# A Mamba-2 layer on one core: decay differences from a six-row product, decay exponentials made once and spread by DMA

## The diff under test

For the decay difference, the three parts of a head's sums and three rows of ones form six rows (`csl`), and three rows of minus ones and the three parts form six others (`csr`); one narrow product per chunk of these gives the difference with its sign turned as before. The two heads of a unit lie at partitions 0 and 32, in two buffers by turns, loaded per unit from `cs_dram` (four small loads, after the unit before last has used the buffer). The exponentials of all sums are made once in the setup and written to `ecs_dram`; `eb` is loaded per unit by two loads that repeat a head's row over 64 partitions. The products of `broadcast(4)` and `broadcast(5)` and ScalarE's exponentials behind them are gone, and the copies to `csg` and the tables `sel` and `nsel` too.

```diff
...
@@
         sq = sb("sq", [P, L])
         yt = sb("yt", [P, L])
         ssq = sb("ssq", [P, L])
-        csg = sb("csg", [SELK, L], BF16)
+        csl = sb("csl", [HEADROWS + CSK, 2, L], BF16)
+        csr = sb("csr", [HEADROWS + CSK, 2, L], BF16)
         hp = sb("hp", [P, 3, NCH, HPG])
         identf = sb("identf", [P, P])
         identb = sb("identb", [P, P], BF16)
         tri = sb("tri", [P, P])
-        sel = sb("sel", [SELK, HPG, HD], BF16)
-        nsel = sb("nsel", [SELK, HPG, 1], BF16)
         ones = sb("ones", [P, 1])
         eps = sb("eps", [P, 1])
         sd = sb("sd", [P, NCH])
@@
         raw_in, rawo_in, par_in = sem("raw_in"), sem("rawo_in"), sem("par_in")
         bcraw_in, bcpar_in = sem("bcraw_in"), sem("bcpar_in")
-        csg_in, hp_in, hpc_in = sem("csg_in"), sem("hp_in"), sem("hpc_in")
+        cs_in = [sem("cs0_in"), sem("cs1_in")]
+        hp_in, hpc_in = sem("hp_in"), sem("hpc_in")
         w_hi = sem("w_hi")
         wsplit = event("wsplit", 1, -1)
@@
         xtr = event("xtr")
         xs_f, xd_f = event("xs_f"), event("xd_f")
-        pc_full = event("pc_full", 6)
+        pc_full = event("pc_full", 4)
         relu = event("relu", 4)
         expd = event("expd", 4)
-        ebd = event("ebd", 2)
+        eb_in = event("eb_in", 32)
         glm = event("glm", 4)
         states = event("states")
         scan = event("scan", NCH - 1)
...
@@
                 for dst, src in ((dtb, a["dt_bias"].unsqueeze(0).broadcast_to([P, NH])),
                                  (alog, a["A_log"].unsqueeze(0).broadcast_to([P, NH])),
                                  (tri[:], a["tri"]), (e127, a["e127"]), (identf[:], a["identf"]),
-                                 (identb[:], a["identb"]), (sel[:], a["sel"]), (nsel[:], a["nsel"])):
+                                 (identb[:], a["identb"])):
                     sp.dma_start(dst, src).then_inc(cin, 16)
                 load_bc(0, 0)
@@
             def load_group(g):
                 n = UPG * g - 1
-                sp.wait_ge(pc_full.sem, pc_full.at(n))
-                sp.dma_start(csg[:], cs_dram[g]).then_inc(csg_in, 16)
                 sp.wait_ge(xs_f.sem, xs_f.at(n))
                 sp.wait_ge(xd_f.sem, xd_f.at(n))
                 sp.dma_start(hp[:, 0:2], hp_dram[g, :, 0:2]).then_inc(hp_in, 16)
                 sp.wait_ge(scan.sem, scan.at(n))
                 sp.dma_start(hp[:, 2], hp_dram[g, :, 2]).then_inc(hpc_in, 16)
+
+            def load_cs(g, v):
+
+                for head in range(2):
+                    r, h = head * HEADROWS, 2 * v + head
+                    src = cs_dram[g].rearrange("(s h) t -> h s t", h=HPG)[h]
+                    sp.dma_start(csl[r:r + SPLITS, v % 2], src).then_inc(cs_in[v % 2], 16)
+                    sp.dma_start(csr[r + SPLITS:r + CSK, v % 2], src).then_inc(cs_in[v % 2], 16)
             def step(g, v, prologue=False, first=False, last=False):
@@
                     sp.wait_ge(s_act, SETUP_ACT)
                     for i in range(SPLITS):
-                        sp.dma_start(csg[i * HPG:(i + 1) * HPG, :],
-                                     csp[0:HPG, i, :]).then_inc(csg_in, 16)
+                        sp.dma_start(cs_dram[:, i * HPG:(i + 1) * HPG, :],
+                                     csp[:, i, :]).then_inc(s_cs, 16)
+                    sp.dma_start(ecs_dram.rearrange("g h t -> (g h) t"), sq[:]).then_inc(s_cs, 16)
                     sp.dma_start(hp[:, 0:2], hpx[:, 0, 0:2]).then_inc(hp_in, 16)
                     sp.dma_start(hp[:, 2], hpx[:, 0, 2]).then_inc(hpc_in, 16)
                     sp.dma_start(hp_dram[:, :, 0:3].rearrange("g p k c h -> p g (k c h)"),
                                  hpx.rearrange("p g k c h -> p g (k c h)")).then_inc(s_hp, 16)
-                    for i in range(SPLITS):
-                        sp.dma_start(cs_dram[:, i * HPG:(i + 1) * HPG, :],
-                                     csp[:, i, :]).then_inc(s_hp, 16)
+                    sp.wait_ge(s_pool, 5)
+                    sp.wait_ge(s_cs, 16 * (SPLITS + 1))
+                    load_cs(0, 0)
+                    load_cs(0, 1)
                     return
                 if v == 0 and not first:
                     load_group(g)
                 if first and v == UPG - 1:
-                    sp.wait_ge(s_hp, 16 * (1 + SPLITS))
+                    sp.wait_ge(s_hp, 16)
                 if v in (0, 3) and not last:
                     load_bc(g + 1, (0, 3).index(v))
                 if not (last and v >= UPG - 2):
@@
                 if not (first and v == 0):
                     sp.wait_ge(wo_lo.sem, wo_lo.at(n - 1))
                 sp.dma_start(rawo[:], wo_w[n]).then_inc(rawo_in, 16)
+                if not (first and v == 0):
+                    sp.wait_ge(y_sum.sem, y_sum.at(n - 1))
+                for head in range(2):
+                    sp.dma_start(eb[head * HD:(head + 1) * HD], ecs_dram[g, 2 * v + head].unsqueeze(0)
+                                 .broadcast_to([HD, L])).then_inc(eb_in.sem, 16)
+                if not (last and v >= UPG - 2):
+
+                    sp.wait_ge(pc_full.sem, pc_full.at(n))
+                    if v < UPG - 2:
+                        load_cs(g, v + 2)
+                    else:
+                        load_cs(g + 1, v + 2 - UPG)
                 if not (last and v >= UPG - 2):
                     sp.wait_ge(conv.sem, conv.at(n, 0))
@@
                 def broadcast(i):
-                    b, half = i % 2, (i // 2 if i < 4 else i % 2)
-                    if v == 0 and i == 0:
-                        pe.wait_ge(csg_in, 16 * (g + SPLITS))
+                    b, half = i % 2, i // 2
+                    if i == 0:
+                        pe.wait_ge(cs_in[v % 2], 16 * 4 * ((UPG // 2) * g + v // 2 + 1))
                     if i >= 2:
                         pe.wait_ge(glm.sem, glm.at(n, i - 2))
                     elif not (first and v == 0):
-                        pe.wait_ge(ebd.sem, ebd.at(n - 1, i))
-                    h = 2 * v + i % 2
-                    sums = csg[:, half * HALF:(half + 1) * HALF]
-                    if i >= 4:
-                        which = sel[:, 2 * v:2 * v + 2].rearrange("k h d -> k (h d)")
-                        pe.matmul(pc[b][:], which, sums, start=True,
-                                  stop=True).then_inc(pc_full.sem, 1)
-                        return
-                    pe.matmul(pc[b][:], sel[:, h, 0:1].broadcast_to([SELK, P]), sums,
-                              start=True, stop=False)
+                        pe.wait_ge(glm.sem, glm.at(n - 1, i + 2))
+                    r = slice(i % 2 * HEADROWS, i % 2 * HEADROWS + CSK)
                     for c in range(4):
-                        t = slice(c * P, (c + 1) * P)
-                        m = pe.matmul(pc[b][:, t], sums[:, t],
-                                      nsel[:, h, 0:1].broadcast_to([SELK, P]),
-                                      start=False, stop=c == 3)
+                        t = slice(half * HALF + c * P, half * HALF + (c + 1) * P)
+                        m = pe.matmul(pc[b][:, c * P:(c + 1) * P], csl[r, v % 2, t],
+                                      csr[r, v % 2, t], start=True, stop=True)
                     m.then_inc(pc_full.sem, 1)
                 def diagonal(half):
@@
                     out_tile(0)
                     out_tile(1)
                 project_z(0)
-                broadcast(4)
-                broadcast(5)
                 project_z(1)
                 pe.wait_ge(xs_f.sem, xs_f.at(n))
...
@@
                 A(csp[:, 1], res1, ACT.Copy).then_inc(s_act, 1)
                 act.wait_ge(s_dve, SETUP_DVE_R2)
                 A(csp[:, 2], res2, ACT.Copy).then_inc(s_act, 1)
+                A(sq[:], pb[:], ACT.Exp).then_inc(s_act, 1)
             def set_hi(k, parity):
@@
                 if keep:
                     keep_half(0, keep_tile, count("a"))
                 if first and v == 1:
-                    act.wait_ge(s_hp, 16 * (1 + SPLITS))
+                    act.wait_ge(s_cs, 16 * (SPLITS + 1))
                 if not (first and v == 0):
                     gate_parts(n - 1, (v - 1) % UPG)
                 if keep:
                     keep_half(1, keep_tile + 1, count("a"))
-
-                if not (first and v == 0):
-                    act.wait_ge(y_sum.sem, y_sum.at(n - 1))
-                for b in range(2):
-                    act.wait_ge(pc_full.sem, pc_full.at(n, 4 + b))
-                    A(eb[:, b * HALF:(b + 1) * HALF], pc[b][:], ACT.Exp).then_inc(ebd.sem, 1)
                 for b in range(2):
                     act.wait_ge(bank_full[b], count("z"))
...
@@
             def decay_off(m):
                 dve.wait_ge(yoff.sem, yoff.at(m))
-                dve.wait_ge(ebd.sem, ebd.at(m))
+                dve.wait_ge(eb_in.sem, eb_in.at(m))
                 dve.tensor_tensor(eb[:, P:], pb[:, P:], eb[:, P:], ALU.mult).then_inc(y_off.sem, 1)
             def gate(m, z_count):
@@
```

(18 more changed lines are left out.)

## The computation

```python
L = jnp.exp(segment_sum(Ac))               # exp(cs[i] - cs[j]) for i >= j, per head and chunk
Gm = jnp.einsum('bcihn,bcjhn->bhcij', C, B)
Y_diag = jnp.einsum('bhcij,bcjhd->bcihd', Gm * L, xs)
...
state_decay = jnp.exp(A_cumsum)            # per head and token
Y_off = jnp.einsum('bckhn,bchdn,bhck->bckhd', C, states, state_decay)
y = (Y_diag + Y_off).reshape(b, l + pad, NH, HD) + D_res
```

## The kernel as it stood

| What | Before |
| --- | --- |
| Median of 3 runs (lowest, highest) | 1927.5 us (1922.08, 1930.74) |
| Profiled execution: its time, its span | 1923.64 us, 1921.8 us |
| Busy: TensorE, VectorE, ScalarE, GpSimd | 1773.0 us (92%), 1484.1 us (77%), 1190.0 us (62%), 879.8 us (46%) |
| Chain that ended last: TensorE, VectorE, issue | 87%, 6%, 4% |
| DMA: moved, mean rate | 70.67 MB, 37 GB/s |
| Written to DRAM once in the setup | `hp_dram` 1536 KB, `cs_dram` 3 x 256 KB |
| Mean granted TensorE clock | 0.964 |

### Its profile

The page is one execution under the profiler, slowest core; times in us unless marked ns, Lnnn a source line. Parts: engine busy times, 40 slices in busy tenths (PEclk is TensorE's granted clock), DMA queues, the critical chain, the costliest instruction groups (busy, mean ns, idle before and its releaser), DMA issues.

```text
span 1921.8 us, 30977 instructions
## 1 busy us (share of the span) xinstructions
PE 1773.0 (92%) x11179; PEld 1056.5 (55%) x11328; DVE 1484.1 (77%) x2073; ACT 1190.0 (62%) x1711; POOL 879.8 (46%) x429
## 2 busy tenths in 40 slices
PE   4599999999999999999999999999999999999855
PEld 2255565565556555555565565556555566556522
DVE  5689777778677886788688886777777887788688
ACT  3477666667666665567566675667666676666423
POOL 1134335564355442673256533654345644564343
PEclk8799999999999998999999998999999999999977
DMA  3111010111110011100110111010101110110201
GB/s 103 54 57 40 17 63 17 39 34 34 30 34 25 32 45 36 40 27 25 47 34 23 34 34 42 28 34 17 58 23 39 34 34 24 34 34 23 77 1 44
DMA packets 40264, 70.67 MB, mean 37 GB/s; under 512 B 13672, under 2 KB 17384, under 8 KB 40088
## 3 DMA queue, kind: packets, MB, share of 16 engines
q1 hardware_dynamic: 40088, 68.41, 11.0%
HBM read 63.65 MB, written 4.46 MB: 35 GB/s over the span
## 4 chain that ended last, share of the span: by engine, by line
PE 87%; DVE 6%; issue 4%; ACT 1%; POOL 1%; DMA 0%; POOLq 0%; SPq 0%; ACTq 0%; DVEq 0%
PE pa L407 19%; PE pa L408 18%; PE pa L406 17%; PE pd L520 8%; PE pb L568 5%; PE pb L598 5%; PE pc L500 4%; PE pc L504 3%; PE pb L552 3%; PE pc L497 2%; PE pa L461 1%; PE pa L608 1%; PE pd L659 1%; DVE xT L981 1%; PE pa L659 1%
## 5 line engine op out<-in xcount | busy, mean ns | idle before, releaser
L981 DVE SCALAR_TENSOR_TENSOR xT<-xpad,par,xT 128x1024 f32<-128x1024 f32 x192 | 428.2, 2230 | 6.8 <-ACT xT L753 2.2
L407 PE MATMUL pa<-hs,ws 128*128 128x512 bf16 x1024 | 395.3, 386 | 10.6 <-issue 9.8
L1369 POOL TENSOR_TENSOR yt<-yt,eb 128x896 f32<-128x896 f32 x64 | 133.7, 2089 | 573.2 <-DVE eb L1031 573.2
L408 PE MATMUL pa<-hs,ws 128*128 128x512 bf16 x1022 | 393.2, 385 | 0.0
L406 PE MATMUL pa<-hs,ws 128*128 128x512 bf16 x957 | 369.1, 386 | 6.4 <-ACT bcT L730 6.1
L1374 POOL TENSOR_TENSOR ys<-yt,ys 128x1024 bf16<-128x1024 f32 x64 | 150.0, 2344 | 232.0 <-ACT ys L776 231.1
L795 ACT ACTIVATE pc<-pc 128x512 f32<-128x512 f32 x256 | 150.0, 586 | 92.4 <-PE pc L504 92.4
L407 PE MATMUL pa<-wo,ys 128*128 128x512 bf16 x512 | 196.4, 384 | 11.7 <-issue 7.3
L1346 POOL TENSOR_TENSOR ws<-raw,ws 128x1024 bf16<-128x1024 f32 x65 | 140.8, 2167 | 135.0 <-ACT ws L719 135.0
L1110 DVE TENSOR_TENSOR gl<-pc,cbm 128x512 f32<-128x512 f32 x256 | 171.9, 683 | 36.2 <-ACT pc L797 36.1
L1158 DVE SCALAR_TENSOR_TENSOR st<-st,hp,pb 128x64 f32<-128x64 f32 x768 | 181.6, 278 | 13.3
(11 more groups left out here) (170 smaller groups left out, 3333.6 us busy)
## 6 DMA issues: line engine op xcount, KB each, us to landing
raw<-in_w_sets SPq DMA_DIRECT2D x65, 512.0 KB, 3.3
rawo<-in_wo_w SPq DMA_DIRECT2D x64, 256.0 KB, 3.1
bcraw<-in_bc_w SPq DMA_DIRECT2D x16, 256.0 KB, 2.7
accg<-in_hT SPq DMA_DIRECT2D x2, 1024.0 KB, 6.1
hs<-in_hidden SPq DMA_DIRECT2D x1, 2048.0 KB, 10.7
out<-acc SPq DMA_DIRECT2D x8, 256.0 KB, 2.1
hp_dram<-accg SPq DMA_DIRECT2D x1, 1536.0 KB
par<-in_pars SPq DMA_DIRECT2D x64, 4.0 KB, 1.6
```

The lines of the kernel that those rows point to most:

```text
L407: pe.matmul(out, lhi, rlo, start=False, stop=False)
L408: return pe.matmul(out, llo, rhi, start=False, stop=stop)
L981: dve.scalar_tensor_tensor(dst, xpad[:, i:i + L], taps[:, i:i + 1], dst, ALU.mult, ALU.add).then_inc(ev_sem, 1)
```

## Timing with the edit

Run time went down by 5.2%.

The changed kernel takes 1824.58 us (median of 4 runs, 1822.61 to 1830.3) against 1926.12 us: 0.948 of the time, 95% interval 0.9462 to 0.9497. The profiled execution has a span of 1821.8 us, 100.0 us less than the one before.

The account below looks back on a forecast made before the run. The prediction took TensorE to bound the kernel where the change acts: 1927.5 - 93 (slots) - 5 (waits) + 14 (start) + 8 (VectorE), about 1851 us, range 1825 to 1886.

Parts of the forecast that it names:

- TensorE bounds, ScalarE does not: Whole kernel: TensorE, busy 92% of the span, holds 87% of the chain of waits; ScalarE is not on it.
- The slots that leave TensorE: Per unit on TensorE: 0.53 us for the `eb` pair plus 0.92 us for four wide decay products; 93 us in all.
- waits that go: TensorE's waits for `gl` ahead of the `eb` products disappear: 4.8 us, entered as 5 us saved.
- the narrow products stay as they were: In the decay difference, four narrow products take 0.23 us and remain; only the 512-column products ahead of them leave.
- The start: Before the first product, sums go through DRAM and reads queue behind the `hp_dram` write: some 14 us added.
- VectorE met more often: In the shortened units TensorE meets VectorE more often: 8 us allowed.
- The rival: Per-unit loads: the in-order queue delivers `eb` late, transposes wait some 2 us per unit; about 1972 us, slower chance 0.05.

## Looking back

### Why the prediction was right, and where its sum was too small

**The main cause.** The kernel takes 5.2% less time because fewer and shorter slots of TensorE, the engine that bounds most units, are spent on the decays. Per pair of heads and half of the tokens the decay difference took 0.992 us of its stream before and 0.338 us after, twice per unit, and the two products for the exponentials of the sums took about 0.63 us per unit and now none. That is 1.95 us in each of 64 units, 125 us. With the six-row product alone the kernel took 1864.51 us, with the loaded exponentials alone 1887.42 us, against 1925.47 us with neither: 61 and 38 us, which add up to what the whole change gives.

**TensorE bounds, ScalarE does not: right.** The forecast took the gain from TensorE's slots and counted ScalarE's relief as nothing. With 71.7 us of exponentials put back on ScalarE the changed kernel took 1823.96 us instead of 1824.58.

**The slots that leave TensorE: the term that was mis-sized.** The forecast took 0.53 us for the two products of the exponentials and 0.92 us for the four wide products ahead of the narrow ones, 1.45 us per unit, 93 us in all; with 5 us for waits that go, and 14 us at the start and 8 us for VectorE against it, that came to 76 us saved, where 101.5 were measured. The traces show 1.95 us per unit, 125 us. The wide products were priced about right: with both heads on the same partitions, where the narrow products run one by one, the decay difference lost 2 x (0.992 - 0.548) = 0.89 us per unit. Two things were missed.

- The step that failed is that the narrow products stay as they were, at 0.23 us for four. In the changed kernel the two heads' rows lie at partitions 0 and 32, and their products run side by side: eight take 0.338 us with the gap behind them. With both heads on the same partitions eight took 0.548 us and the kernel 1846.19 us, so the placing of the rows is worth 21.6 us of the 101.5. The changed kernel shows it in one place by itself. In a unit where the second head's four products came late because they waited for VectorE, one timeline row holds both halves:

```profile
784.58 0.91 PE L519 MATMUL pc<-csr,csl 6*128 6x128 bf16 x8
```

  Its exact starts are 784.583, .650, .706, .762, then 785.102, .168, .224, .280 us: each head alone goes at 56 to 67 ns, nothing pairs, and the row lasts 0.91 us instead of 0.41. The Trainium skill has this on its page "TensorE: Matmul & The Clock Gate", section "Part 3: Packing small matmuls — row/col tiling": products whose operands begin in different strips of 32 partitions run at the same time in one array. The trace agrees in kind, with starts 14 ns apart against some 4 ns there; here the 14 ns count.
- It took the two products for the exponentials from their own starts, 0.53 us. The product ahead of them began 0.312 us before them, where its like are 0.216 us apart, so the pair also cost a gap of 0.096 us ahead, 6 us in 64 units. The row ahead of the pair at 907.84 us in the kernel before:

```profile
907.52 0.38 PE L408 MATMUL pa<-hs,ws 128*128 128x512 bf16 x1
```

  The Trainium skill, "TensorEngine Tiling (Array Packing)", section "Key Properties", says that a change of the tiling mode drains TensorE; a gap of about 0.1 us stands in the trace on both sides of products of 48 rows among products of 128, and behind those of six rows (0.147 us from the last start where 56 ns separate two of them). That the drain is its cause was not tested.

**The start: right, a little less.** The forecast allowed 14 us for sums that now go through DRAM and stand behind the writes of the setup. The first decay product began 10.3 us later, at 96.58 instead of 86.30 us, after a wait of 11.53 us that a DMA, the load of the sums, ended. With the exponentials loaded but the sums still copied inside SBUF it began at 87.13 us, so the delay belongs to the six-row half.

**VectorE met more often: right in kind; the clock took part.** The forecast allowed 8 us for it, and it took off 5 us for the waits for `gl` (VectorE's product of the decays with C B) that stood ahead of the two products that go.

- In the fourth and sixth unit of the second to the seventh group, VectorE also runs the taps of the next group's B or C. There the distance between units fell by 1.36 instead of 1.95 us: 12 x 0.59 = 7 us. In the unit of the split row above the taps end at 781.84 us, ScalarE's exponential that comes behind them at 784.3 us and `gl` at 785.04 us; TensorE's second head begins at 785.10 us. Being late it also loses its place beside the first head, so that the eight products take 0.84 us instead of 0.338, 0.5 of the 0.59 us:

```profile
777.92 3.92 DVE L988 SCALAR_TENSOR_TENSOR bcT<-xpad,bcpar,bcT 128x1024 f32<-128x1024 f32 x3 [2.54 <-ACT bcT L743]
...
784.35 0.69 DVE L1117 TENSOR_TENSOR gl<-pc,cbm 128x512 f32<-128x512 f32 x1 [0.92 <-ACT pc L810]
```

- The eight units of the first group became 10.9 us shorter instead of 8 x 1.95 = 15.6, 5 us less. All 4.8 us of the waits for `gl` had stood there, but their end gained nothing: longer waits for `st`, VectorE's states, came in their place (7.1 us instead of 2.0 over the whole span). In the longest, in the third unit, TensorE stood still from 135.52 to 138.92 us, and from 138.17 us the granted clock was 0.50, 1.2 GHz, for 6.83 us. That unit took 29.63 us instead of 27.49 us before, when its clock was 1.00, 2.4 GHz, throughout. That unit before, and the stretch at 1.2 GHz after (start and end, length, busy time of TensorE, its weight loads, VectorE, ScalarE and GpSimd, granted clock, DMA share, GB/s):

```profile
127.57:155.06 27.49, 25.01 (x160) 14.70 (x163) 25.49 (x41) 18.94 (x27) 11.76 (x6) 1.00 0.20 58
```

```profile
138.17:145.00 6.83, 6.08 (x21) 4.15 (x22) 4.80 (x8) 3.24 (x6) 1.51 (x1) 0.50 0.11 38
```

- The clock took 3.4 us more, which the forecast had not. The second unit of the third and of the fifth group now had a mean granted clock of 0.93, with 3.41 us at 1.2 GHz, where it was 1.00 before. They took 24.60 us, while the same unit of the seventh group, at 1.00, took 22.92 us. What made the clock fall there is not shown. Of the third group, before and after:

```profile
532.32:557.19 24.87, 24.55 (x162) 14.82 (x163) 19.97 (x37) 16.18 (x23) 14.10 (x8) 1.00 0.09 31
```

```profile
515.52:540.12 24.60, 24.60 (x157) 14.70 (x157) 19.88 (x35) 15.21 (x21) 13.03 (x7) 0.93 0.17 54
```

**The rival did not come.** The forecast's way to a slower end was a late `eb`. VectorE's waits ahead of the product made from it (55.3 us in all) ended with TensorE's product and never with a DMA; the load takes 3.9 us and is issued in the unit before the one that uses it.

**The mended sum.** 125 us from TensorE's slots, less 10 us at the start, 7 us in the twelve units with taps, 5 us in the first group and 3.4 us at the lower clock in two units, is near the 100 us of the two profiles. Over the whole span the mean granted clock went from 0.964 to 0.958.

### What to carry to other kernels

Price a product on a saturated TensorE by the distance from the start ahead of it to the start behind it, with the gaps that a change of row count brings, and look at which partitions the operands of short products lie: with one head's rows at partition 0 and the other's at 32, two products started in the time of one here. Work taken from an engine that waits anyway (72 us of ScalarE's here) is worth nothing by itself, while work moved from TensorE to little used DMA engines was worth its whole slot, 0.64 us per unit. Once the leading engine is relieved, ask unit by unit who comes next: here VectorE already took back almost a third of the gain in the units with extra work.

### What the runs showed of the hardware that was not expected

The program gives four products of one head and then four of the other. With both heads on the same partitions they started one after another, 56 ns apart. With the heads at partitions 0 and 32 the first two starts were 14 ns apart, the third came 52 ns later, and all eight had begun within 0.192 us, though one head alone needs 0.179 us from its first start to its fourth. So the second head's first product did not wait for the first head's fourth. The records do not name the partitions, but they carry the signal that the program hangs on each head's fourth product. With shared partitions the signals are on the fourth and the eighth start in all 128 groups of eight. With partitions 0 and 32 they are on the seventh and the eighth, the last pair, in 109 of the 128; in 14 others the second head came late and they are on the fourth and the eighth. So in those 109 the fourth products of the two heads started as a pair, 12 to 15 ns apart, and the heads ran side by side although the program gives one head first.
